# A statically scheduled four-layer graph network: a new plan, with graph 0's first normalisation on VectorE

## What was changed

No instruction is added or taken out: the three tables get new values, and nothing else in the code differs. `norm0` of graph 0, second half, goes from GpSimd to VectorE (`"norm0": "GVGV"` becomes `"VVGV"`). All slots are new, so each engine's order is new, and many owners and banks differ: 13 of the 32 head copies `pt` are VectorE's, where 7 were; three of the four `adj_hl` high parts go from ScalarE to VectorE; the split of the query and key weights (`qk_hi`) goes from VectorE to ScalarE; `alpha` of two graphs and `y1_lo` of two graphs go from VectorE to GpSimd. In the diff below the lines of `DUE` with the first steps, `scores` and the last steps are shown; the others change in the same way.

```diff
--- before.py
+++ after.py
@@ -28,82 +28,84 @@
 DUE = {
...
-    "stats0_a": (301,), "moments0_a": (346,), "norm0_a": (365,), "stats0": (406, 946, 1157, 1535),
-    "moments0": (451, 1024, 1261, 1636), "norm0": (475, 1052, 1393, 1758), "rstd0": (529, 1204, 1299, 1686),
-    "turn0": (541, 1214, 1564, 1961), "qk_hi": (566,), "qk_lo": (598,), "xt0_hi": (605, 1283, 1628, 2030),
-    "v0_hi": (654, 706), "xt0_lo": (667, 1355, 1698, 2093), "qkp_mm": (674,), "v0_lo": (727, 752), "qkp_ml": (764,),
...
-    "bias_turn": (1257,), "split_hi": (1385, 1277, 1726, 1836, 2237, 2352, 2336, 2519),
...
-    "scores": (3205, 3470, 4726, 5511, 6008, 6586, 7278, 7631),
...
-    "xw0_bias": (10128, 11101, 12094, 12582), "hid": (10295, 10255, 11649, 11688, 12680, 12720, 12943, 12903),
-    "x_out": (10368, 10334, 11821, 11788, 12854, 12820, 13016, 12982),
-    "store": (10373, 10339, 11826, 11793, 12859, 12825, 13021, 12987),
+    "stats0_a": (301,), "moments0_a": (346,), "norm0_a": (365,), "stats0": (446, 946, 1112, 1526),
+    "moments0": (491, 1024, 1190, 1626), "norm0": (510, 1052, 1571, 1677), "rstd0": (515, 1056, 1294, 2341),
+    "turn0": (559, 1180, 1842, 1755), "qk_hi": (566,), "qk_lo": (607,), "v0_hi": (621, 711),
+    "xt0_hi": (649, 1244, 1921, 1819), "v0_lo": (667, 757), "xt0_lo": (712, 1326, 2013, 1886), "qkp_mm": (718,),
...
+    "w_own": (1206, 1849, 2563, 2727), "bias_turn": (1224,),
...
+    "scores": (3243, 3650, 4646, 5448, 5831, 6751, 7155, 8051),
...
+    "hid_m1": (10738, 11932, 12733, 12933), "hid": (12399, 10916, 11815, 11976, 12753, 12793, 13016, 12976),
+    "x_out": (12499, 10967, 11867, 12144, 12927, 12894, 13089, 13056),
+    "store": (12504, 10972, 11872, 12149, 12932, 12899, 13094, 13061), "hid_m0": (12308, 11767, 12709, 12956),
...
 OWNER = {
-    "qk_hi": "V", "qk_lo": "V", "v0_hi": "SS", "v0_lo": "VG", "split_hi": "SVSSSVSS", "split_lo": "VVGGGGVG",
-    "adj_t": "SSSS", "adj_hi": "SSSS", "adj_lo": "GGGV", "norm0_a": "V", "norm0": "GVGV", "qk0": "VVSS",
-    "x1_bias": "GGGG", "norm1": "SGSV", "q1": "SSVS", "k1": "SVVS", "pt": "SVSSSVSSVVSSVSSSSSVVSSSSSSSSSSSS",
-    "s_wide": "GVVG", "r": "VVVV", "c_hi": "VSVV", "c_lo": "GGVV", "x2_bias": "GGGG", "norm2": "GSGG",
-    "norm3": "VSGS", "alpha": "VVVV", "alpha_hi": "SVVS", "alpha_lo": "GGGV", "xw1": "VSVS", "y1_hi": "SSVS",
-    "y1_lo": "VVVV", "xw0": "SSVS", "xw0_bias": "VGVG",
+    "qk_hi": "S", "qk_lo": "V", "v0_hi": "SS", "v0_lo": "GG", "split_hi": "SVSSVSSS", "split_lo": "VGGGGGVG",
+    "adj_t": "SSSV", "adj_hi": "SVVV", "adj_lo": "GGGV", "norm0_a": "V", "norm0": "VVGV", "qk0": "SVVS",
+    "x1_bias": "GGGG", "norm1": "SSSV", "q1": "SVVS", "k1": "SSSS", "pt": "SSSVSVVVVSVSSSSVSSSVSVSVSSSSVVVS",
+    "s_wide": "GVGG", "r": "SVVS", "c_hi": "VSVS", "c_lo": "GGGV", "x2_bias": "GGGV", "norm2": "GGGS",
+    "norm3": "SSVG", "alpha": "VGGV", "alpha_hi": "SSVS", "alpha_lo": "GGGV", "xw1": "VVVS", "y1_hi": "VVSS",
+    "y1_lo": "GVGV", "xw0": "VVVS", "xw0_bias": "GVGG",
...
 FIRST_BANK = {
-    "bias_turn": (6,), "adj_turn": (0, 4, 6, 6), "turn0": (0, 5, 7, 7), "qkp_mm": (1,), "v0_mm": (2, 0, 4, 2),
...
-    "scores": (7, 0, 1, 4, 6, 4, 2, 3, 2, 3, 6, 5, 3, 6, 5, 4, 2, 6, 1, 5, 6, 1, 4, 5, 2, 7, 1, 0, 1, 4, 3, 7),
...
+    "bias_turn": (4,), "adj_turn": (4, 6, 7, 7), "turn0": (0, 5, 5, 6), "qkp_mm": (1,), "v0_mm": (2, 0, 4, 2),
...
+    "scores": (7, 0, 1, 4, 4, 2, 3, 1, 6, 2, 3, 0, 4, 0, 2, 3, 3, 4, 6, 7, 6, 2, 3, 4, 6, 3, 1, 0, 3, 6, 1, 5),
...
```

More of the change, by code:

```diff
@@ L30 @@
     "load_w": (10, 9, 13, 15, 17, 18, 19, 20), "load_bv": (16,), "load_rows": (21,), "load_edge": (22,),
[5 rows of a table removed]
-    "adj_t": (889, 1234, 1677, 1981), "adj_hi": (952, 1332, 1778, 2184), "v0_ml": (963, 1493, 2004, 2340),
-    "near_mm": (1010, 1655, 2240, 2543), "adj_lo": (1023, 1501, 1975, 2291), "w_own": (1224, 1824, 2386, 2699),
-    "bias_turn": (1257,), "split_hi": (1385, 1277, 1726, 1836, 2237, 2352, 2336, 2519),
-    "w_all": (1280, 1895, 2441, 2785), "bias_cols": (1311,), "w_max": (1322, 1939, 2590, 2860),
@@ L40 @@
-    "split_lo": (1475, 1415, 1797, 2118, 2392, 2602, 2423, 2857), "w_exp": (1437, 2079, 2635, 2905),
[6 rows of a table removed]
-    "scores": (3205, 3470, 4726, 5511, 6008, 6586, 7278, 7631),
[L48 to L55, removed]
[3 rows of a table removed]
-    "tail_rows": (3981,), "edge_dots": (4227, 4536, 4630),
-    "context": (4466, 5347, 5891, 6710, 7798, 7916, 9121, 9238), "edge_shares": (4725,), "e_const": (4759,),
@@ L61 @@
-    "edge_weights": (4773,), "s_inv": (4787, 6289, 8024, 8933), "s_wide": (4820, 6374, 8107, 8970),
-    "r_turn": (5078, 6448, 8176, 9077), "r": (5143, 6554, 8283, 9157), "c": (5484, 6872, 8412, 9391),
-    "c_hi": (5605, 7298, 8483, 9462), "c_lo": (5657, 7369, 8529, 9587), "x2_mm": (5749, 7445, 8590, 9560),
[3 rows of a table removed]
-    "h_lo": (6675, 8628, 9330, 10506), "u2_ml": (6958, 8874, 9844, 10664), "u_hi": (7051, 8958, 9989, 10758),
[9 rows of a table removed]
-    "e_exp": (9194, 10705, 11781, 12083), "alpha": (9260, 10772, 11855, 12193),
@@ L78 @@
-    "alpha_hi": (9332, 10893, 11934, 12265), "alpha_lo": (9404, 10958, 11984, 12372),
[5 rows of a table removed]
-    "x_out": (10368, 10334, 11821, 11788, 12854, 12820, 13016, 12982),
-    "store": (10373, 10339, 11826, 11793, 12859, 12825, 13021, 12987),
[5 rows of a table added]
+    "adj_turn": (947, 1237, 1600, 1799), "v0_ml": (991, 1455, 2263, 2051), "adj_t": (1011, 1301, 1664, 2089),
+    "adj_hi": (1073, 1386, 1737, 2183), "near_mm": (1080, 1645, 2409, 2560), "adj_lo": (1151, 2636, 1801, 2296),
+    "w_own": (1206, 1849, 2563, 2727), "bias_turn": (1224,),
@@ new lines @@
+    "split_hi": (1356, 1246, 1713, 1868, 2262, 2259, 2336, 2538), "w_all": (1281, 2029, 2660, 2823),
+    "split_lo": (1427, 1389, 2087, 1944, 2436, 2779, 2424, 3033), "bias_cols": (1420,),
+    "w_max": (1487, 2149, 2764, 2865), "w_exp": (1532, 2194, 2809, 2948), "w_prob": (1642, 2390, 2899, 3152),
[6 rows of a table added]
+    "scores": (3243, 3650, 4646, 5448, 5831, 6751, 7155, 8051),
+    "masked": (3635, 3566, 3497, 3413, 3903, 4031, 4248, 4596, 4927, 4790, 4858, 4995, 5729, 5797, 5592, 5660, 6104,
+        5975, 6172, 6361, 6964, 6895, 7032, 7101, 7367, 7299, 7436, 7642, 8405, 8195, 8473, 8264),
@@ new lines @@
+    "neg": (3976, 4288, 3632, 3504, 4132, 4460, 4444, 4687, 5018, 4881, 4950, 5087, 5820, 5889, 5690, 5752, 6195,
+        6066, 6264, 6517, 7055, 7035, 7124, 7192, 7463, 7447, 7527, 7734, 8501, 8517, 8565, 8485),
+    "exp": (4029, 4311, 3700, 3527, 4155, 4680, 4532, 4778, 5102, 4905, 5003, 5201, 5910, 6009, 5713, 5812, 6255,
+        6156, 6673, 6575, 7157, 7058, 7354, 7255, 7502, 7994, 7650, 7797, 8938, 8692, 8790, 8544), "orow": (3634,),
+    "x1_bias": (4148, 3648, 4304, 3992),
+    "heads_turn": (4185, 4461, 3861, 3774, 4323, 4887, 5025, 5112, 5243, 5069, 5156, 5404, 6089, 6274, 5998, 5955,
+        6405, 6318, 6875, 6708, 7370, 7279, 7669, 7413, 7712, 8175, 7800, 8008, 9077, 8896, 8939, 8758),
@@ new lines @@
+    "tail_rows": (3827,),
+    "pt": (4253, 4631, 3931, 3842, 4409, 5080, 5140, 5202, 5321, 5348, 5261, 5468, 6452, 6354, 6107, 6043, 6772,
+        6403, 6939, 6788, 7601, 7777, 7748, 7504, 7945, 8239, 7896, 8092, 9141, 8959, 9020, 8889),
+    "edge_dots": (4159, 4317, 4411), "edge_shares": (4573,), "e_const": (4664,), "edge_weights": (4756,),
+    "context": (4770, 5287, 5572, 6590, 7457, 7890, 8313, 9422), "s_inv": (5063, 6240, 7626, 9080),
+    "s_wide": (5103, 6268, 7658, 9147), "r_turn": (5200, 6362, 7756, 9357), "r": (5299, 6429, 7854, 9421),
@@ L86 @@
+    "c": (5424, 6728, 8072, 9560), "c_hi": (5496, 6821, 8148, 9631), "c_lo": (5547, 6892, 8276, 9698),
[4 rows of a table added]
+    "u_hi": (7452, 8642, 9701, 10758), "u_lo": (7565, 8744, 9818, 10855), "x3_mm": (7574, 9215, 10055, 10856),
[8 rows of a table added]
+    "e_relu": (9470, 10551, 11508, 12045), "e_exp": (9557, 10638, 11595, 12133),
[7 rows of a table added]
+    "x_out": (12499, 10967, 11867, 12144, 12927, 12894, 13089, 13056),
+    "store": (12504, 10972, 11872, 12149, 12932, 12899, 13094, 13061), "hid_m0": (12308, 11767, 12709, 12956),
 }
 OWNER = {
-    "qk_hi": "V", "qk_lo": "V", "v0_hi": "SS", "v0_lo": "VG", "split_hi": "SVSSSVSS", "split_lo": "VVGGGGVG",
@@ L101 @@
-    "turn1": (6, 6, 6, 0), "q1_mm": (7, 7, 4, 1), "k1_mm": (7, 5, 5, 7), "v1_mm": (6, 1, 6, 2),
-    "scores": (7, 0, 1, 4, 6, 4, 2, 3, 2, 3, 6, 5, 3, 6, 5, 4, 2, 6, 1, 5, 6, 1, 4, 5, 2, 7, 1, 0, 1, 4, 3, 7),
-    "heads_turn": (3, 4, 5, 0, 6, 4, 3, 3, 0, 5, 2, 6, 2, 4, 0, 3, 3, 2, 1, 7, 4, 6, 6, 4, 2, 4, 0, 0, 5, 5, 6, 3),
[3 rows of a table removed]
+    "bias_turn": (4,), "adj_turn": (4, 6, 7, 7), "turn0": (0, 5, 5, 6), "qkp_mm": (1,), "v0_mm": (2, 0, 4, 2),
+    "turn1": (6, 6, 6, 5), "q1_mm": (7, 0, 4, 7), "k1_mm": (7, 5, 6, 5), "v1_mm": (6, 6, 6, 2),
@@ L107 @@
+    "scores": (7, 0, 1, 4, 4, 2, 3, 1, 6, 2, 3, 0, 4, 0, 2, 3, 3, 4, 6, 7, 6, 2, 3, 4, 6, 3, 1, 0, 3, 6, 1, 5),
```

(1 more changed line is left out.)

## What the kernel has to compute

```python
def layernorm(x): return (x - mean(x)) / sqrt(var(x) + 1e-5)
# layer 0
h = maximum(layernorm(x), 0)
q, k = split(h @ W_qk.T, 2); v = h @ W_v.T
w = sum((q @ k.T / 8) * adj, axis=-1, keepdims=True)
x = x + softmax(w, axis=1) * v
# layer 1, 8 heads of 32
h = maximum(layernorm(x), 0)
q, k, v = h @ Wq.T + bq, h @ Wk.T + bk, h @ Wv.T + bv
scores = (q @ k.T) * 32 ** -0.5 * (adj + adj)
x = x + (softmax(scores) @ v) @ Wo.T + bo
# layer 2
h = maximum(layernorm(x), 0)
x = x + (adj @ (h @ W + b)) / sum(adj, axis=-1)
# layer 3, three hops
h = maximum(layernorm(x), 0)
Xw = h @ Wv + bv; sj = Xw @ aw[:256]; si = Xw @ aw[256:]
t = adj * exp(leaky_relu(sj + si.T + ab, 0.2)); t = t / sum(t, axis=-1)
H = h @ Wk[0] + bk[0] + (t @ h) @ Wk[1] + bk[1] + (t @ t @ h) @ Wk[2] + bk[2]
x = x + relu(H)
```

## Baseline

| | value |
|---|---|
| median of 3 runs | 142.32 us (141.39 to 142.53) |
| time of the profiled execution | 142.54 us |
| span of its slowest core (core 1) | 140.7 us |
| span of the 8 cores | 137.5 to 140.7 us |
| TensorE (PE) busy | 129.9 us, 92% |
| VectorE (DVE) busy | 118.4 us, 84% |
| ScalarE (ACT) busy | 91.7 us, 65% |
| GpSimd (POOL) busy | 71.4 us, 51% |
| chain that ended last | 76% PE, 7% POOL, 7% DVE, 3% ACT, 3% DMA |

### Profiler output for the unedited kernel

One profiled execution on the slowest core, in us unless ns is written; L12 is line 12 of the kernel. 1 busy time (PEld: TensorE's weight loads), 2 busy tenths in 40 slices (PEclk: granted clock), 3 DMA queues, 4 the chain that ended last, 5 costly groups with the idle time before them and its releaser, 6 DMA issues.

```text
span 140.7 us, 3412 instructions; the slowest of 8 cores (137.5 to 140.7 us)
## 1 busy us (share of the span) xinstructions
PE 129.9 (92%) x1127; PEld 117.3 (83%) x1127; DVE 118.4 (84%) x409; ACT 91.7 (65%) x253; POOL 71.4 (51%) x150
## 2 busy tenths in 40 slices
PE   5779979989799999999999999999999998999970
PEld 5669959869779978966988887998899998999960
DVE  3426498999999999969999899978899987799893
ACT  3032357886568984969999999999517381656410
POOL 2350799999657952115912255409539349404030
PEclk9999999999999999999999999999999999999999
DMA  4789882497000000000000000000000110001004
GB/s 104 156 248 327 208 238 84 57 178 120 4 5 2 0 5 2 0 0 5 0 0 5 2 2 5 0 0 5 0 0 0 42 37 2 0 25 54 0 7 142
DMA packets 7672, 7.29 MB, mean 52 GB/s; under 512 B 740, under 2 KB 7528, under 8 KB 7656
## 3 DMA queue, kind: packets, MB, share of 16 engines
q1 hardware_dynamic: 7656, 7.08, 20.4%
HBM read 6.03 MB, written 1.05 MB: 50 GB/s over the span
## 4 chain that ended last, share of the span: by engine, by line
PE 76%; POOL 7%; DVE 7%; ACT 3%; DMA 3%; issue 2%; DVEq 0%; SPq 0%; ACTq 0%
PE work L937 44%; PE work L923 16%; PE work L1042 6%; PE work L1057 5%; POOL spare L443 3%; DMA x_even<-in_x 3%; POOL rstd L435 2%; PE work L1065 1%; PE work L1030 1%; DVE x_odd L637 1%; PE work L954 1%; POOL adj_hl L391 1%; ACT xt_hl L510 1%; DVE stats L709 1%; ACT adj_t L514 1%
## 5 line engine op out<-in xcount | busy, mean ns | idle before, releaser
L541 ACT ACTIVATE heads<-heads,s_neg 128x256 f32<-128x256 f32 x64 | 31.8, 503 | 4.4 <-POOL s_neg L422 4.3
L804 DVE CUSTOM_DVE_ANT_0 heads<-work,adj_n 128x256 f32<-128x256 f32 x64 | 23.4, 417 | 0.5 <-PE work L1042 0.4
L937 PE MATMUL work<-w_v,xt_hl 128*128 128x256 f32 (+2 forms) x108 | 19.5, 328 | 1.2 <-ACT xt_hl L510 1.1
L937 PE MATMUL work<-w_h,xt_hl 128*128 128x256 f32 (+1 forms) x144 | 19.4, 283 | 0.0
L937 PEld LDWEIGHTS work<-w_v,xt_hl 128*128 128x128 f32 x108 | 16.6, 210 | 2.8 <-issue 2.5
L937 PEld LDWEIGHTS work<-w_h,xt_hl 128*128 128x128 f32 x144 | 17.8, 189 | 0.0
L923 PE MATMUL work<-ident,heads 128*128 128x128 f32 x128 | 17.8, 276 | 0.0
L923 PEld LDWEIGHTS work<-ident,heads 128*128 128x128 f32 x128 | 14.2, 140 | 2.5 <-issue 2.5
L510 ACT ACTIVATE xt_hl<-work 128x512 fp32r<-128x512 f32 x12 | 7.0, 594 | 11.6 <-PE work L923 11.6
L937 PE MATMUL work<-left_hl,adj_hl 128*128 128x258 f32 (+1 forms) x96 | 13.7, 286 | 0.8 <-ACT left_hl L589 0.8
L551 ACT ACTIVATE heads<-work 128x512 f32<-128x512 f32 x25 | 14.1, 588 | 0.0
(11 more groups left out here) (144 smaller groups left out, 301.3 us busy)
## 6 DMA issues: line engine op xcount, KB each, us to landing
adj_n<-in_adj SPq DMA_DIRECT2D x4, 256.0 KB, 7.1
heads<-in_L_gnn_Wk SPq DMA_DIRECT2D x4, 256.0 KB, 9.8
out_x<-x_even SPq DMA_DIRECT2D x8, 128.0 KB, 2.1
x_even<-in_x SPq DMA_DIRECT2D x3, 256.0 KB, 6.5
edge_rows<-in_L_gnn_bk SPq DMA_DIRECT2D x3, 128.0 KB, 8.5
x_even<-in_x SPq DMA_DIRECT2D x2, 128.0 KB, 2.9
heads<-in_L_gnn_W_v SPq DMA_DIRECT2D x2, 128.0 KB, 3.8
heads<-in_L_gnn_Wq SPq DMA_DIRECT2D x1, 256.0 KB, 6.6
```

The source lines that it names most:

```text
L541: last = nc.scalar.activation(row_slot(g, h)[:, at], row_slot(g, h)[:, at], ACT.Exp, bias=s_neg[:, g, h, r:r + 1], accum_out=s_sum[:, g, r ...
L804: last = nc.vector.tensor_tensor_reduce(row_slot(g, h)[:, r * N:(r + 1) * N], scores_ps(g, h)[:, r * N:(r + 1) * N], adj_n[:, g, r, :], SC ...
L937: last = nc.tensor.matmul(dst[:, r], lhs(p, k, r), rhs(q, k, r), start=begins, stop=ends)
```

## Timing with the edit

Run time went up by 1.6%.

| | before | after |
|---|---|---|
| median | 141.85 us (4 runs, 140.94 to 142.53) | 144.56 us (4 runs, 143.86 to 146.63) |
| span of the slowest core, profiled execution | 140.7 us | 142.7 us |
| VectorE busy, page | 118.4 us | 122.2 us |
| ScalarE busy, page | 91.7 us | 90.1 us |
| GpSimd busy, page | 71.4 us | 82.0 us |

The ratio after to before is 1.0156, with a 95% interval of 1.0097 to 1.0215: the new plan is slower by about 2.2 us. Ratios here leave out runs that are over 1.5% above the fastest of the same kernel or in which one die is slower: here 146.63, a run in which one core took 144.8 us.

What follows compares the result with a forecast made beforehand. It took a serial chain to bind the start, then VectorE and later ScalarE in the attention. Its sum was 142.3 - 1.6 + 0.9 = 141.6 us, with a range of 139.7 to 143.5 us.

Steps and rivals of the forecast that it cites:

- The start gains 1.6 us: Before the attention: faster normalisation of graph 0 and a hidden wait for graph 2's together gain at most 1.6 us.
- 0.9 from the moved normalisation: Head of the chain: graph 0's second half normalised on VectorE, transpose starts near 6.2 us, not 7.06; 0.8 to 0.9 us gained.
- 0.7 from the wait at 21 us: At 21.10 us TensorE waits 0.68 us for graph 2's normalisation on GpSimd; putting graph 3's transpose first should hide it.
- 0.9 us is given back there: Full engines of the attention, and waits of the unfamiliar order, were to cost 0.9 us of the start's gain.
- The new owners even out the load: Six head copies go from ScalarE to VectorE, some later VectorE work to GpSimd; load evened out, none removed.
- The tables as a forecast: Whole plan: new table ends 0.7 us later, but longer planned durations at the start include part of the old slip.
- The strongest way to be slower: VectorE's added copies and casts delay softmax maxima, TensorE waits: 3 us lost, 143.7 us; chance of over 1% slower 0.20.

## Review

### Why the prediction was wrong

The main cause of the measured outcome: in the new plan GpSimd works longer beside VectorE (81.7 us busy against 71.9, each on a core at full speed), and VectorE's operations on SBUF are stretched while it does: by each instruction's duration less the shortest of its form, 7.8 us in all against 2.8. TensorE then waits for VectorE, 1.1 us in three waits where before has none, and the section from graph 0's first scores to the last matmul takes 100.83 us instead of 99.01. With GpSimd's long operations cut to 32 of 256 columns in both plans, the sections are 98.68 and 98.33 us: 1.47 of the 1.82 us are gone with those operations. The cut takes away the stretch and also shortens GpSimd's own steps, some of which were VectorE's in the old plan, and these two shares weren't parted. That the stretch alone has a share is shown by one kernel beside itself: on core 3 of the new plan the product `w_v * a_w` at 44.8 us took 1.78 us, and on core 5 it took 0.94 us. There the first of GpSimd's two additions began before the product, at 44.55 us, and not after it, and the two took 1.78 us instead of 1.42:

```profile
44.79 0.94 DVE L617 CUSTOM_DVE_ANT_0 v_rows<-w_v,a_w 128x256 f32<-128x256 f32 x1
```

```profile
44.55 1.78 POOL L388 TENSOR_TENSOR x_even<-x_odd,o_row 128x256 f32<-128x256 f32 x2
```

Most of the 0.84 us that VectorE won there is still there at the end: the section is 100.06 us on core 5 and 100.83 us on core 3. TensorE's wait of 0.60 us for VectorE at 50.09 us isn't there on core 5. How much a stretch costs depends on what waits for it: with GpSimd's row additions moved some 10 us later in the new plan, 1.6 us of stretch went, and the section fell by 0.40 us only.

Of the whole loss of about 2.2 us the section accounts for 1.8. The remaining 0.4 us lies within the intervals of the times, and its cause stays open.

Point by point:

- *The start gains 1.6 us: 0.9 from the moved normalisation, 0.7 from the wait at 21 us.* This is the step with the largest error, 1.5 us: up to the first scores the new plan gained about 0.1 us on cores at full speed, and nothing on the slowest (38.14 us against 38.01). The transpose did begin earlier on the slowest core (6.43 us against 7.06, though still after a wait of 0.89 us), the wait for graph 2's normalisation did go, and the move by itself, put into the old plan alone, gave 140.66 against 142.19 us, a ratio of 0.9905 (0.9867 to 0.9943). But the 0.9 us was read from the slowest core, where x arrived late; on the cores that ran at full speed TensorE waited at most 0.50 us for that normalisation. The 0.7 us was read there too; on a core at full speed (core 5) that wait was 1.73 us. In the new plan other waits took the place of both, for which the sum had no term. On core 3 TensorE waits 1.5 us in two pieces for the `qk0` copies of graphs 1 and 2 on VectorE, and 0.5 us for one on ScalarE:

```profile
PE work L1032 <- DVE qk L742: 1.5, 2, 0.9
...
PE work L1032 <- ACT qk L521: 0.5, 1, 0.5
```

- *In the attention VectorE and ScalarE bind, so 0.9 us is given back there.* This term's size failed: 1.82 us was given back behind the first scores, twice as much. Which part is the attention's can't be read off, as the two plans interleave other steps differently: the attention's last product ends 2.8 us later after the first scores, and what follows takes 1.0 us less. With 0.1 us gained and 1.8 us given back the prediction's own sum is 142.3 - 0.1 + 1.8 = 144.0 us.

- *The new owners even out the load without removing any.* This is the step that failed in kind. The work was as good as unchanged, 128.2 and 128.5 us if every instruction takes the shortest duration of its form, but a step's duration isn't a property of the step alone. Where GpSimd got elementwise steps such as `alpha` and `y1_lo`, or its row additions met other steps of VectorE in the new order, VectorE's steps took longer. No term of the sum had a price for that, although the trace of before had the stretch in it: the normalisation of a graph in layer 1, two instructions, took 1.18 us there beside GpSimd's row additions, and two such instructions took 0.73 us in the new plan with those additions moved away.

- *The tables as a forecast: the new one ends 0.7 us later, but plans with longer durations at the start, so that much is no loss.* The last output of the old table was 8 us late in the trace. Correcting durations at the start did not make the new table's rest true: from the first scores on, the two plans end 1.8 us apart, while the tables put them 0.35 us apart (from slot 3205 to 13016 is 98.11 us, from 3243 to 13089 is 98.46 us).

- *The strongest way to be slower: VectorE is held up by more copies and casts, 143.7 us.* It was the right side and nearly the right size, 144.56 us measured. The engine was right and the reason only in part: it is VectorE that TensorE waits for, but its work, counted so, grew by 0.3 us and its stretch by about 5. That the size came out near is luck: 3 us lost against 1.6 us gained stood there, and 1.8 against 0.1 was measured.

The Trainium skill has this rule in "SBUF — State Buffer", section "Who interferes with whom": a VectorE instruction in a two-port performance mode, or one with two SBUF inputs beside a GpSimd instruction that reads SBUF, shares one port pair with GpSimd, and whichever starts second blocks until the first is done. The trace agrees on which instructions collide: the product `w_v * a_w` has two SBUF inputs, took 1.78 us on one core and 0.94 us on another with GpSimd longer in turn, and the attention's masking, which reads one operand from PSUM, stayed at 0.41 to 0.42 us beside the same row additions. For how long one blocks, core 3 differs: the product sat out both of GpSimd's additions and ended at 46.62 us, 0.3 us after the second of them. Who was first there can't be told: the product's record starts at 44.84 us and the first addition's at 44.92, but VectorE's product before it ended at 44.91.

### What to carry to other kernels

Where a static plan moves elementwise work from VectorE to GpSimd, price it with both: the longer operation on GpSimd, and the VectorE operations on SBUF that will run beside it. Look in the trace for one form of instruction with two durations; if the long ones overlap GpSimd's, the plan's table of durations is wrong by that much, and a search over orders will find plans that are only good in the table. And take one part of such a change alone: here one letter gained 1%, and the new plan around it lost 1.6%.

### What was not expected of the hardware

VectorE's product of 1.78 us outlasted two GpSimd instructions that ran back to back (1.42 us together), not one; alone it takes 0.41 us.

TensorE's low level at the start came on different cores in different runs. In before, the two cores whose first transpose came at 6.93 us or later, after 0.84 and 0.97 us of idle time, ran their matmuls at half speed until about 14 us and ended at 140.6 and 140.7 us, the others at 137.5 to 139.2. With the normalisation on VectorE in the old plan, no core of ten runs was over 139.3 us. That an earlier first transpose is the reason fits this, but the idle time before it was not varied by itself, and it can't be the only one. With the new plan's start and the old plan's rest one core began its first transpose at 5.88 us without idle time before it, and still had a granted clock of 0.51 from 30 to 35 us and ended at 141.1 us. In the whole change the earlier transpose did not help against this: each of its four runs has one or two cores with a mean clock of 0.976 or less.
